# Gathers in runs of two with the state ahead of the sums, POOL's drains replaced by semaphores, and the last stage's outputs moved from ScalarE and GpSimd to VectorE

## The chip, the cores and the metric

One core of one Trainium2 chip runs the kernel. The time is the device time of the whole program in microseconds (us); lower is better. The engines are PE (TensorE, matrix products and transposes), DVE (VectorE), ACT (ScalarE), POOL (GpSimd) and SP (SyncE, which issues DMAs here). Each works through its own queue in order. They hand work on through semaphores: an instruction can raise one when it is done, and another engine waits until it has reached a value.

## The reference, cut to what matters

The input is 16 sequences ("batches" below) of 256 tokens with 128 features. Four blocks follow each other, each added to its input and normalised over the features:

```python
x = norm(x + attention_0(x))   # 16 heads of 64, a band mask, W1/silu/W2 ahead of q, k, v
x = norm(x + experts(x))       # 16 experts 128 -> 512 -> 128, every token goes to its best 4, weighted
x = norm(x + attention_1(x))   # 16 heads of 8, low-rank terms folded into the weights
x = norm(x + cell(x))          # a gated recurrent cell

def cell(x):                                  # the 16 batches are the steps in time
    for xt in x:                              # c keeps its shape (256 x 128) over the steps
        f, i = sigmoid(xt@wf.T + c@uf.T + bf), sigmoid(xt@wi.T + c@ui.T + bi)
        g = tanh(xt@wc.T + c@uc.T + bc)
        c = f*c + i*g
    return tanh(einsum("tbi,oi->tbo", x, wo) + c_final@uo.T + bo)
```

The last line matters here. The product of x with wo can be made batch by batch while the cell runs; only the term with the final c comes at the end, the same for all batches.

## The kernel before, in words

**Stages.** Stage 1 (to about 675 us) is the first attention, batch after batch, and the choice of experts. It ends each batch with eight scatters (L544): the normalised rows go into a DRAM table `xs`, ordered by expert. POOL issues them as indirect DMAs of 128 rows each, two in each of four steps. Stage 2 (to about 976 us) runs the experts over tiles of 128 rows and writes their outputs back to `xs`. Stage 3 (to about 1400 us) does, for one batch after another, everything that is left. The end (to 1445 us) adds the final state's term, the tanh and the last normalisation.

**An iteration of stage 3.** `attention_loop` calls `attention(b, par)` on PE, ACT, DVE and SP, and POOL has `outputs(b, par)`; b runs from -1 to 17. Several batches are in work at once: iteration b gathers the expert outputs of batch b+5 (POOL), weighs and sums those of b+4 (ACT, POOL), normalises b+3, makes its keys and queries for b+2, takes the maxima of the scores of b+1 (DVE), does exponentials and the products with v for b (ACT, PE), the output projection of b-1, and the cell's step for b-2. `has(b, off)` says whether batch b+off exists; so iterations -1 to 10 gather, and iterations 2 to 17 do the cell. An iteration has eight steps, p = 0 to 7. In each PE makes the scores of two heads for the exponentials (L935) and of two for the maxima (L1018); ACT takes the exponentials of 128x1024 values at once (L1183); DVE takes two maxima (L1512). In even steps PE makes the product with v (L947) and ACT copies it out (L1187).

**Gathers.** `fetch(b, par, half)` issues four indirect DMAs in a row, each fetching one row of `xs` for each of 128 partitions into `yk`. The positions of a half come into a small tile `posc` first. `outputs` calls: the power for the norms (`deviations`), four gathers, the copies of the normalised rows (`keep`), the sum of the four experts' rows (`combine`, from step 6 on, once ACT has weighed them), the cell's new state (`new_state`), the other four gathers. In stage 2 the gathers of the first batches are issued one by one, one every tile or two (`fetch_paced`).

**The cell.** At step 4 PE makes the gates f and i, at step 6 the gate g and, in the other half of the same PSUM bank (`shared(GB)`, bank 6), the product of x with wo. ACT takes the tanh of the gate (L1208) and copies that product into `xo_all` (L1209), which lets the bank go (`free0`). POOL computes the new state and adds the bias `bo2` to `xo_all` (L650). At step 7 the same bank takes PE's transposes of the newly normalised rows (L1002, L1006); they wait for `free0`. `outputs_in(c)` later puts four batches of `xo_all` back into PSUM, where the final state's term is added. In the last two iterations DVE, not POOL, computes the state (L1608 to L1612).

**Keys and queries.** At step 1 PE makes them for batch b+2, ACT and DVE split each into three bf16 parts (`parts_of`, step 2), SP stores these to DRAM and loads them back stacked; PE waits for the stack at step 0 of the next iteration.

Of the kernel before, what the change touches and what calls it, by code (L numbers as in the profile page):

```python
# [112 lines left out]
def build(nc, t, out):  # L113
    ctx = ExitStack()
    with ctx:
# [127 lines left out]
        posc = sb("posc", [128, 2, TT * TOPK // 2], u32)  # L243
# [47 lines left out]
        def rows_of(b):  # L291
# [16 lines left out]
            yk_in0 yk_in1 gates_in weighed comb_done var2_ready pow2_ready posc_ready xo_kept h_full fin_dve var3_ready pow3_ready scale_ready h_act fin_ready out_done""".split()  # L308
# [190 lines left out]
        def _(pool):  # L499
# [85 lines left out]
            def fetch(b, par, half, begin=0, end=TT * TOPK // 2):  # L585

                if has(b, 5):
                    slot, count = (par + 2) % 3, TT * TOPK // 2
                    if begin == 0:
                        need_alone(pool, f"yk_in{half}", 16 * count * (b + 5))  # L590
                        if half == 0:
                            need_alone(pool, "comb_done", b + 3)
                            g.tensor_copy(gcur[:, slot, :], gate_all[:, bass.ds(b + 5, 1), :].rearrange("q o k -> q (o k)")).then_inc(s["gates_in"], 1)
                        first = bass.ds((b + 5) * TT * TOPK + count * half, count)
                        g.tensor_copy(posc[:, half, :], pos_all[:, first]).then_inc(s["posc_ready"], 1)
                        need_alone(pool, "posc_ready", 2 * (b + 5) + (half + 1))
                    for n in range(begin, end):
                        g.indirect_dma_start(out=yk[:, slot, count * half + n, :], out_offset=None, in_=xs,  # L598
                                             in_offset=bass.IndirectOffsetOnAxis(posc[:, half, n:n + 1], 0)).then_inc(s[f"yk_in{half}"], 16)

            def fetch_paced(b, half, n, tiles):

                for k in range(TT * TOPK // 2):
                    at_tile(n + k * tiles)
                    fetch(b, b % 3, half, k, k + 1)
# [19 lines left out]
            def combine(b, par):  # L625

                if has(b, 4):
                    need_alone(pool, "weighed", 2 * (b + 5))
                    y4 = yk[:, (par + 1) % 3, :, :].rearrange("q (i k) d -> q i k d", i=TT)
                    g.tensor_tensor(y4[:, :, 0:2, :], y4[:, :, 0:2, :], y4[:, :, 2:4, :], ALU.add)  # L630
                    g.drain()
                    g.tensor_tensor(acc, y4[:, :, 0, :], y4[:, :, 1, :], ALU.add)
                    g.drain()
                    g.tensor_tensor(acc, acc, x_all[:, bass.ds((b + 4) * TT, TT), :], ALU.add).then_inc(s["comb_done"], 1)

            def new_state(b):

                if has(b, -2) and not (isinstance(b, int) and b >= B):
                    need_alone(pool, "gate_act", b - 1)
                    g.tensor_scalar(tf[:, :], tf[:, :], 1.0, 0.5, ALU.add, ALU.mult)  # L640
# [1069 lines left out]
```

## Time and profile before

| | |
|---|---|
| median of 3 runs | 1426.08 us (1421.41 to 1426.82) |
| the profiled execution, from first to last instruction (its span; the page gives no other time of its own) | 1445.1 us |
| busy: PE, DVE, ACT, POOL | 1272.4 (88%), 1014.5 (70%), 931.4 (64%), 770.7 us (53%) |
| granted TensorE clock, mean | 0.96 of full speed |
| chain that ended last | PE 60%; DVE 10%; issue 8%; ACT 7%; another core or an unknown queue 4%; DMA 3% |

The profiled execution is one of its own, taken with the hardware profiler; it took 19.0 us longer than the median of the runs. The chain is followed back from the last instruction: at each step to what released it. "Issue" is time in which an engine waited for nothing that the profile shows. "Another core or an unknown queue", called "remote" in the rows of waits, is a semaphore that changed without an instruction or DMA in the profile that fits; this program has one core. PE's ends of matmuls are modelled, not measured.

### The profile page before, as it was taken

To read this page: it belongs to the slowest core of one execution; us is meant where nothing else is said; L and a number is where in the kernel's file an instruction comes from. 1 tells how busy PE (TensorE), PEld (TensorE's weight loads), DVE (VectorE), ACT (ScalarE), POOL (GpSimd) and SP (SyncE) were. 2 spreads that over 40 slices of the span, in tenths; PEclk is the share of its full clock that TensorE was granted. 3 is DMA by queue.
4 is the path that set the end of the run, shared out by engine and by line. 5 is a ranking of instruction groups with operands and counts; after the bars stand their busy time and mean duration, and the time that the engine had idled before them with its cause. 6 is when DMAs were issued, how large, how long until landed. Compare 5 with 4: busy or idle time off the path is not lost.

```text
span 1445.1 us, 36685 instructions
## 1 busy us (share of the span) xinstructions
PE 1272.4 (88%) x9756; PEld 971.6 (67%) x9756; DVE 1014.5 (70%) x3763; ACT 931.4 (64%) x2825; POOL 770.7 (53%) x981
## 2 busy tenths in 40 slices
PE   7999999999999999984899998996787788788973
PEld 3777776777777777764899998993455455455652
DVE  2677777777777777775677776766787677678835
ACT  5878777777777778772465665653565555556644
POOL 1557777777777777775222121235466666664132
PEclk9999999999999999997899999997899989999997
DMA  9612222221112222221222223222323223222102
GB/s 340 206 60 74 73 73 73 73 73 54 47 51 72 69 71 71 73 74 58 62 71 82 77 82 90 81 79 65 80 58 78 67 53 85 58 61 64 36 1 59
DMA packets 149016, 110.98 MB, mean 77 GB/s; under 512 B 12833, under 2 KB 137249, under 8 KB 148770
## 3 DMA queue, kind: packets, MB, share of 16 engines
q1 hardware_dynamic: 139842, 92.45, 22.0%
q0 software_dynamic: 8192, 16.79, 4.1%
q8 instruction: 46, 0.75, 0.2%
q14 instruction: 72, 0.59, 0.1%
q10 hardware_dynamic: 864, 0.39, 0.1%
HBM read 47.27 MB, written 61.93 MB: 76 GB/s over the span
## 4 chain that ended last, share of the span: by engine, by line
PE 60%; DVE 10%; issue 8%; ACT 7%; another core or an unknown queue 4%; DMA 3%; SPq 3%; DVEq 3%; ACTq 1%; POOL 0%; POOLq 0%
PE psum L911 9%; PE psum L922 8%; PE psum L798 6%; PE psum L835 6%; PE psum L853 5%; PE psum L746 4%; PE psum L815 3%; PE psum L753 3%; PE psum L947 3%; PE psum L747 3%; ACT wall L1183 2%; PE psum L935 2%; PE psum L1018 2%; ACT P L1153 2%
## 5 line engine op out<-in xcount | busy, mean ns | idle before, releaser
L554 POOL TENSOR_SCALAR P<-P,rinv 128x192 f32<-128x192 f32 (+1 forms) x384 | 308.5, 816 | 158.7 <-DVE rinv L1335 151.7
L1153 ACT ACTIVATE P<-shifted,least 128x192 f32<-128x192 f32 (+1 forms) x512 | 240.2, 470 | 100.6 <-DVE least L1321 99.1
L1175 ACT ACTIVATE hid<-psum,wA 128x128 f32<-128x128 f32 x576 | 164.4, 368 | 123.8 <-PE psum L911 120.2
L1512 DVE TENSOR_REDUCE mx<-psum 128x2 f32<-128x512 f32 x256 | 165.2, 687 | 66.4 <-PE psum L1018 42.3
L1321 DVE CUSTOM_DVE_ANT_0 shifted<-psum,band 128x192 f32<-128x192 f32 (+1 forms) x512 | 168.9, 385 | 27.5 <-PE psum L798 27.2
L598 POOL DMA_INDIRECT yk<-xs,posc x128 | 125.6, 981 | 107.4 <-DVE wA L1473 57.6
L1183 ACT ACTIVATE wall<-psum 128x1024 f32<-128x1024 f32 x128 | 130.8, 1022 | 65.7 <-PE psum L935 47.5
L911 PE MATMUL psum<-xgT,wA 128*128 128x128 f32 x1152 | 156.0, 279 | 2.0 <-ACT hid L1175 1.4
L922 PE MATMUL psum<-wB,hid 128*128 128x128 f32 x1152 | 152.6, 276 | 0.0
L911 PEld LDWEIGHTS psum<-xgT,wA 128*128 128x128 f32 x1152 | 143.3, 195 | 3.2 <-ACT hid L1175 1.8
L835 PEld LDWEIGHTS psum<-ident,P 128*128 128x128 f32 x1024 | 117.6, 141 | 35.8 <-issue 29.4
L544 POOL DMA_INDIRECT xs<-x1c,pos x120 | 120.3, 1002 | 39.1 <-issue 35.1
L922 PEld LDWEIGHTS psum<-wB,hid 128*128 128x128 f32 x1152 | 140.6, 193 | 0.0
L835 PE MATMUL psum<-ident,P 128*128 128x128 f32 x1024 | 134.9, 275 | 3.6 <-POOL P L554 1.5
L798 PE MATMUL psum<-kT,qT 64*128 64x192 f32 (+1 forms) x1024 | 131.5, 375 | 0.6 <-DVE least L1321 0.6
L853 PE MATMUL psum<-PT,V 128*64 128x256 f32 (+1 forms) x1024 | 111.0, 359 | 0.7 <-DVE PT L1309 0.7
L798 PEld LDWEIGHTS psum<-kT,qT 64*128 64x128 f32 x1024 | 80.2, 186 | 38.6 <-issue 36.9
L1153 ACT ACTIVATION_READ_ACCUMULATOR P<-shifted,least 128x1 f32 x512 | 95.9, 187 | 0.0
L1473 DVE COPY wA<-wall 128x516 f32 x144 | 63.0, 437 | 41.5 <-ACT hid L1175 28.0
L1309 DVE COPY PT<-psum 128x448 f32<-128x448 f32 x128 | 79.1, 618 | 16.9 <-PE psum L853 7.3
L746 PE MATMUL psum<-hT,wg 128*128 (+1 forms) x256 | 88.9, 429 | 1.4 <-ACT kT L1110 0.9
L1476 DVE COPY wB<-wall 128x640 f32 x144 | 74.2, 515 | 20.9 <-DVE yrow L1502 1.5
(261 smaller groups left out, 2537.0 us busy)
## 6 DMA issues: line engine op xcount, KB each, us to landing
xs<-zrow SPq DMA_DIRECT2D x34, 1024.0 KB
xg<-xs SPq DMA_DIRECT2D x144, 64.0 KB, 1.8
xs<-yrow SPq DMA_DIRECT2D x144, 64.0 KB
wall<-in_wall SPq DMA_DIRECT2D x1, 8232.0 KB, 36.3
qkd<-parts SPq DMA_DIRECT2D x64, 96.0 KB
kst<-qkd SPq DMA_DIRECT2D x22, 128.0 KB
qst<-qkd SPq DMA_DIRECT2D x22, 128.0 KB
wall<-qkd SPq DMA_DIRECT2D x20, 128.0 KB
```

The source lines that it names most:

```text
L554: g.tensor_scalar(x, x, rinv[:, par, n:n + 1], None, ALU.mult).then_inc(s["pn_ready"], 1)
L746: mm(J[:, 0:N], wg[:, r * 128:(r + 1) * 128], tok, start=True, stop=True)
L798: last = mm(bk[:, c0:c0 + w], qT[64 * h:64 * h + 64, p, it * 128:(it + 1) * 128], kT[64 * h:64 * h + 64, p, 0:w], start=True, stop=True)
L835: last = nc.tensor.transpose(bk[:, c0:c0 + 128], P[:, par1, it, h, jt * 128:(jt + 1) * 128], ident[:, :])
L853: last = mm(OTB[64 * h:64 * h + 64, k * N + c0:k * N + N], V[:, jt, r * 128 + 64 * h:r * 128 + 64 * h + 64], PT[:, k, h, keys], start=(jt ...
L911: mm(up(n, f), wA[:, n % 4, f * 128:(f + 1) * 128], xgT[:, n % 4, :], start=True, stop=True).then_inc(s["up_mm"], 1)
L922: last = mm(DN[n % 2][:, 0:D], hid[:, m, f, :], wB[:, m, f * D:(f + 1) * D], start=(f == 0), stop=(f == FC - 1))
L1153: last = sc.activation(P[:, par, it, h, 0:w], shifted[:, par, it, h, 0:w], ACT.Exp, scale=-1.0, bias=least[:, par, n:n + 1], accum_out=row ...
L1175: sc.activation(hid[:, n % 4, f, :], up(n, f), ACT.Gelu, bias=wA[:, n % 4, F + f:F + f + 1]).then_inc(s["hid_ready"], 1)
L1183: sc.activation(pc[:, p % 4, :, :, :].rearrange("q h j n -> q (h j n)"), ST, ACT.Exp, scale=SCALE1).then_inc(s["exps1"], 1)
L1321: v.tensor_tensor_reduce(out=shifted[:, par, it, h, 0:w], in0=bk[:, c0:c0 + w], in1=band[:, it, 0:w], scale=-SCALE0, scalar=3.0e38, op0=AL ...
L1512: v.tensor_reduce(out=mx[:, :, h], in_=SB[(par + 1 + h) % 3].rearrange("q (i n) -> q i n", i=TT), axis=mybir.AxisListType.X, op=ALU.max).t ...
```

## The change

Five edits. (1) `outputs` issues the eight gathers of a batch in four runs of two: after the power, after the cell's state, after the sums, and, once DVE has taken the sixth maximum of the next iteration, at the end. (2) The positions and the gates' weights of a batch are copied once, ahead of everything (`rows_wanted`), into three rotating slots. (3) The state comes ahead of the sums. (4) In `combine` and `new_state` a semaphore of POOL's own takes each drain's place. (5) The product of x with wo leaves PSUM with its bias in one DVE addition at step 7; ACT's copy and POOL's addition go, and PE's `outputs_in` waits for the bank's semaphore instead of POOL's. A line with the new semaphores' names is cut here.

```diff
--- before.py
+++ after.py
@@ -240,7 +240,7 @@
         lora_b = sb("lora_b", [RANK, 4, D], c=e1)
         e1.close()
         yk = sb("yk", [128, 3, TT * TOPK, D])
-        posc = sb("posc", [128, 2, TT * TOPK // 2], u32)
+        posc = sb("posc", [128, 3, TT * TOPK], u32)
         gcur = sb("gcur", [128, 3, TT * TOPK])
         sums = sb("sums", [128, 2 * TT, D])
         acc, res2 = sums[:, 0:TT, :], sums[:, TT:2 * TT, :]
...
@@ -582,27 +582,33 @@
                 for k in range(2):
                     pool.wait_ge(s[f"ys_out{k}"], 8 * n)
 
-            def fetch(b, par, half, begin=0, end=TT * TOPK // 2):
+            def rows_wanted(b, par):
+
+                if has(b, 5):
+                    slot = (par + 2) % 3
+                    need_alone(pool, "comb_done", b + 3)
+                    g.tensor_copy(gcur[:, slot, :], gate_all[:, bass.ds(b + 5, 1), :].rearrange("q o k -> q (o k)")).then_inc(s["gates_in"], 1)
+                    g.tensor_copy(posc[:, slot, :], pos_all[:, bass.ds((b + 5) * TT * TOPK, TT * TOPK)]).then_inc(s["posc_ready"], 1)
+
+            def fetch(b, par, begin, end):
 
                 if has(b, 5):
                     slot, count = (par + 2) % 3, TT * TOPK // 2
-                    if begin == 0:
-                        need_alone(pool, f"yk_in{half}", 16 * count * (b + 5))
-                        if half == 0:
-                            need_alone(pool, "comb_done", b + 3)
-                            g.tensor_copy(gcur[:, slot, :], gate_all[:, bass.ds(b + 5, 1), :].rearrange("q o k -> q (o k)")).then_inc(s["gates_in"], 1)
-                        first = bass.ds((b + 5) * TT * TOPK + count * half, count)
-                        g.tensor_copy(posc[:, half, :], pos_all[:, first]).then_inc(s["posc_ready"], 1)
-                        need_alone(pool, "posc_ready", 2 * (b + 5) + (half + 1))
+                    need_alone(pool, "posc_ready", b + 6)
                     for n in range(begin, end):
-                        g.indirect_dma_start(out=yk[:, slot, count * half + n, :], out_offset=None, in_=xs,
-                                             in_offset=bass.IndirectOffsetOnAxis(posc[:, half, n:n + 1], 0)).then_inc(s[f"yk_in{half}"], 16)
+                        if n % count == 0:
+                            need_alone(pool, f"yk_in{n // count}", 16 * count * (b + 5))
+                        g.indirect_dma_start(out=yk[:, slot, n, :], out_offset=None, in_=xs,
+                                             in_offset=bass.IndirectOffsetOnAxis(posc[:, slot, n:n + 1], 0)).then_inc(s[f"yk_in{n // count}"], 16)
 
             def fetch_paced(b, half, n, tiles):
 
                 for k in range(TT * TOPK // 2):
                     at_tile(n + k * tiles)
-                    fetch(b, b % 3, half, k, k + 1)
+                    if half == 0 and k == 0:
+                        rows_wanted(b, b % 3)
+                    first = TT * TOPK // 2 * half + k
+                    fetch(b, b % 3, first, first + 1)
 
             def deviations(b):
 
@@ -627,35 +633,36 @@
                 if has(b, 4):
                     need_alone(pool, "weighed", 2 * (b + 5))
                     y4 = yk[:, (par + 1) % 3, :, :].rearrange("q (i k) d -> q i k d", i=TT)
-                    g.tensor_tensor(y4[:, :, 0:2, :], y4[:, :, 0:2, :], y4[:, :, 2:4, :], ALU.add)
-                    g.drain()
-                    g.tensor_tensor(acc, y4[:, :, 0, :], y4[:, :, 1, :], ALU.add)
-                    g.drain()
+                    g.tensor_tensor(y4[:, :, 0:2, :], y4[:, :, 0:2, :], y4[:, :, 2:4, :], ALU.add).then_inc(s["sum_part"], 1)
+                    need_alone(pool, "sum_part", 2 * (b + 1) + 1)
+                    g.tensor_tensor(acc, y4[:, :, 0, :], y4[:, :, 1, :], ALU.add).then_inc(s["sum_part"], 1)
+                    need_alone(pool, "sum_part", 2 * (b + 1) + 2)
                     g.tensor_tensor(acc, acc, x_all[:, bass.ds((b + 4) * TT, TT), :], ALU.add).then_inc(s["comb_done"], 1)
 
             def new_state(b):
 
                 if has(b, -2) and not (isinstance(b, int) and b >= B):
                     need_alone(pool, "gate_act", b - 1)
-                    g.tensor_scalar(tf[:, :], tf[:, :], 1.0, 0.5, ALU.add, ALU.mult)
-                    g.tensor_scalar(ti[:, :], ti[:, :], 1.0, None, ALU.add)
-                    g.drain()
-                    g.tensor_tensor(c2[:, :], c2[:, :], tf[:, :], ALU.mult)
-                    g.tensor_tensor(tg[:, :], tg[:, :], ti[:, :], ALU.mult)
-                    g.drain()
+                    g.tensor_scalar(tf[:, :], tf[:, :], 1.0, 0.5, ALU.add, ALU.mult).then_inc(s["gated_part"], 1)
+                    g.tensor_scalar(ti[:, :], ti[:, :], 1.0, None, ALU.add).then_inc(s["gated_part"], 1)
+                    need_alone(pool, "gated_part", 4 * (b - 2) + 2)
+                    g.tensor_tensor(c2[:, :], c2[:, :], tf[:, :], ALU.mult).then_inc(s["gated_part"], 1)
+                    g.tensor_tensor(tg[:, :], tg[:, :], ti[:, :], ALU.mult).then_inc(s["gated_part"], 1)
+                    need_alone(pool, "gated_part", 4 * (b - 2) + 4)
                     g.tensor_tensor(c2[:, :], c2[:, :], tg[:, :], ALU.add).then_inc(s["scan_done"], 1)
-                if has(b, -2):
-                    need_alone(pool, f"free{GB[0]}", tally[GB[0]].before(b, GB[1] + 1))
-                    xo = xo_all[:, bass.ds((b - 2) * TT, TT), :]
-                    g.tensor_tensor(xo, xo, bo2[:, :].rearrange("q (o d) -> q o d", o=1).to_broadcast([128, TT, D]), ALU.add).then_inc(s["xo_kept"], 1)
 
             def outputs(b, par):
+                rows_wanted(b, par)
                 deviations(b)
-                fetch(b, par, 0)
+                fetch(b, par, 0, 2)
                 keep(b)
+                new_state(b)
+                fetch(b, par, 2, 4)
                 combine(b, par)
-                new_state(b)
-                fetch(b, par, 1)
+                fetch(b, par, 4, 6)
+                if has(b, 5):
+                    need_alone(pool, "max_done", H1 * (b + 2) + 6)
+                fetch(b, par, 6, 8)
 
             def combine_ahead(b, n):
 
@@ -1056,7 +1063,7 @@
 
             def outputs_in(c):
 
-                need(pe, "xo_kept", 4 * (c + 1))
+                need(pe, f"free{GB[0]}", tally[GB[0]].before(4 * c + 5, GB[1] + 1))
                 if c == 0:
                     need(pe, "exps1", 8 * B)
                 if c in (1, 2):
@@ -1206,7 +1213,6 @@
                     if p == 6 and has(b, -2):
                         need_full(act, b, GB)
                         sc.activation(tg[:, :], shared(GB)[:, 0:N], ACT.Tanh, bias=gcol[:, 2:3]).then_inc(s["gate_act"], 1)
-                        sc.activation(xo_all[:, bass.ds((b - 2) * TT, TT), :].rearrange("q i d -> q (i d)"), shared(GB)[:, N:2 * N], ACT.Copy).then_inc(s[f"free{GB[0]}"], 1)
                     if p == 5 and has(b, 1):
                         maxima_row(b, TMA, (par + 1) % 3, 0)
                     if p in (5, 6) and has(b, 3) and has(b, 4):
@@ -1604,6 +1610,10 @@
 
                         for k in range(3):
                             parts_of(b, k)
+                    if p == 7 and has(b, -2):
+                        need(dve, "gate_act", b - 1)
+                        v.tensor_tensor(xo_all[:, bass.ds((b - 2) * TT, TT), :], shared(GB)[:, N:2 * N].rearrange("q (i d) -> q i d", i=TT),
+                                        bo2[:, :].rearrange("q (o d) -> q o d", o=1).to_broadcast([128, TT, D]), ALU.add).then_inc(s[f"free{GB[0]}"], 1)
                     if p == 7 and isinstance(b, int) and b >= B:
                         dve.wait_ge(s["gate_act"], b - 1)
                         v.scalar_tensor_tensor(tf[:, :], tf[:, :], 1.0, c2[:, :], ALU.add, ALU.mult)
```

## Rows read from the trace of the kernel before

**Rows 1.** Windows, gathering iterations (last, sum of twelve): length, busy PE to POOL, clock, DMA.

```profile
1267.13:1294.30 27.17, 21.78 (x178) 14.34 (x182) 18.50 (x59) 15.08 (x32) 17.23 (x24) 0.87 0.26 65
sum 313.64, PE 240.13 PEld 154.09 DVE 225.35 ACT 173.96 POOL 191.46; mean PE 20.01 PEld 12.84 DVE 18.78 ACT 14.50 POOL 15.95
```

**Rows 2.** Windows: the two iterations after those, step 1 to step 1.

```profile
1294.30:1316.85 22.55, 19.37 (x175) 13.46 (x174) 18.94 (x58) 15.08 (x32) 11.94 (x17) 1.00 0.27 67
1316.85:1339.43 22.58, 19.44 (x175) 13.60 (x174) 19.23 (x58) 13.47 (x25) 7.94 (x12) 1.00 0.24 56
```

**Rows 3.** The chain of stage 3 (985 to 1400 us), shares by line.

```profile
by line: another core or an unknown queue 14.4%; PE psum L947 9.1%; issue 8.9%; ACT wall L1183 8.5%; PE psum L935 8.2%; PE psum L1018 5.9%; DVE mx L1512 3.8%; ACT yk L1229 3.4%; PE psum L1034 2.1%; PE psum L974 2.1%; DMA qst<-qkd 2.0%; DMA 
```

**Rows 4.** Waits, 1000 to 1400 us: who for whom, us, times, longest.

```profile
ACT oTc L1187 <- remote: 32.0, 12, 4.3
DVE mx L1512 <- remote: 16.6, 10, 3.5
```

**Rows 5.** Time line of POOL: start us, us, instruction, [idle before <-releaser].

```profile
1236.08 0.72 POOL L634 TENSOR_TENSOR sums<-sums,x_all 128x256 f32<-128x256 f32 x1 [0.23 <-issue]
...
1240.40 0.73 POOL L650 TENSOR_TENSOR wall<-wall,bo 128x256 f32 x1
...
1242.08 1.54 POOL L598 DMA_INDIRECT yk<-xs,posc  x1 [0.82 <-POOL posc L595]
...
1246.43 0.94 POOL L598 DMA_INDIRECT yk<-xs,posc  x1 [0.30 <-issue]
...
1251.95 1.03 POOL L598 DMA_INDIRECT yk<-xs,posc  x1 [0.82 <-POOL posc L595]
1253.29 0.96 POOL L598 DMA_INDIRECT yk<-xs,posc  x1 [0.30 <-issue]
...
1255.80 0.94 POOL L598 DMA_INDIRECT yk<-xs,posc  x1 [0.30 <-issue]
```

**Rows 6.** Time line of PE in the same iteration.

```profile
1244.54 1.07 PE L947 MATMUL psum<-wall,v 128*32 128x256 f32 x16 [0.24 <-DVEq L1596]
...
1258.89 0.38 PE L1002 MATMUL psum<-ident,x2c 128*128 128x128 f32 x2
1259.11 0.38 PE L1006 MATMUL psum<-ident,x3c 128*128 128x128 f32 x2
1260.73 1.03 PE L935 MATMUL psum<-qst,kst 128*128 128x256 bf16 x4 [1.25 <-ACT wall L1183]
```

**Rows 7.** Time line of ACT in the same iteration.

```profile
1248.34 0.38 ACT L1187 ACTIVATE oTc<-psum 128x256 f32<-128x256 f32 x1 [2.97 <-remote]
...
1254.93 0.38 ACT L1187 ACTIVATE oTc<-psum 128x256 f32<-128x256 f32 x1 [1.13 <-remote]
1257.87 0.47 ACT L1208 ACTIVATE tg<-psum,gcol 128x256 f32<-128x256 f32 x1 [2.55 <-remote]
1258.24 0.38 ACT L1209 ACTIVATE wall<-psum 128x256 f32 x1
```

**Rows 8.** Time line of POOL in stage 1: one pair of scatters.

```profile
500.25 1.09 POOL L544 DMA_INDIRECT xs<-x1c,pos  x1 [0.66 <-issue]
501.64 0.96 POOL L544 DMA_INDIRECT xs<-x1c,pos  x1 [0.30 <-issue]
```

**Rows 9.** The chain of stage 1 (60 to 660 us), shares by line.

```profile
by line: PE psum L798 14.2%; PE psum L835 13.7%; PE psum L853 12.3%; issue 9.6%; PE psum L815 7.7%; PE psum L746 7.5%; PE psum L753 6.5%; PE psum L747 5.2%; ACT P L1153 3.7%; DVE shifted L1321 3.3%; DVE OT L1313 1.9%; DVE hot L1358 1.1%; DV
```

**Rows 10.** The chain in the first iteration without gathers: start us, us, what.

```profile
1328.62 7.42 DMA wall<-qkd
```

**Rows 11.** Time line of DVE in the iteration of rows 5 to 7.

```profile
1242.61 1.28 DVE L1512 TENSOR_REDUCE mx<-psum 128x2 f32<-128x512 f32 x2
...
1247.46 0.42 DVE L1540 TENSOR_TENSOR sums<-psum,x_all 128x256 f32<-128x256 f32 x1 [0.25 <-issue]
...
1259.38 0.29 DVE L1594 TENSOR_TENSOR otok<-psum,dinv 128x32 f32<-128x32 f32 x2
```

**Rows 12.** The chain at the last state: start us, us, what.

```profile
1413.52 0.42 DVE tf L1609
```

More of the change, by code:

```diff
@@ L307, in build @@
             qkd_out stk zeros_out nm_ready x2_ready x2_kept x3_ready x3_kept gate_act scan_done
-            yk_in0 yk_in1 gates_in weighed comb_done var2_ready pow2_ready posc_ready xo_kept h_full fin_dve var3_ready pow3_ready scale_ready h_act fin_ready out_done""".split()
+            yk_in0 yk_in1 gates_in weighed sum_part comb_done gated_part var2_ready pow2_ready posc_ready h_full fin_dve var3_ready pow3_ready scale_ready h_act fin_ready out_done""".split()
         s = {n: sem(n) for n in names}
```

## The prediction, made blind

> **What bounds the kernel now.** I read the page's chain first, then the chain stretch by stretch, then the windows of single iterations, and at last the time lines of ACT, PE and POOL side by side. The changed code runs in the third stage (985 to 1400 us). There the chain's largest entry is no engine: 14.4% of 415 us, some 60 us, is waiting for "another core or an unknown queue" [rows 3]. The waits view shows who waits: ACT before its copy of O (32.0 us in 12 waits) and VectorE before its row maxima (16.6 us in 10), both put down to "remote", that is, to no releaser that the profile found [rows 4]. There is only one core, so I looked for what else happens then. In one iteration, POOL issues four gathers from 1242.08 to 1247.37 and four more from 1251.95 to 1256.74 [rows 5]. PE's products for O are over at 1245.61 [rows 6], yet ACT, which waits for nothing else, starts its copy at 1248.34, 0.97 us after the first run of gathers ends [rows 7]. In the second run ACT idles 1.13 us before the copy and 2.55 us before the tanh, which starts 1.13 us after that run's end [rows 7]. So PE's signals reach the other engines late while a run of gathers is in flight, and are let go about 1 us after its last one.
>
> What this costs: the twelve iterations that gather take 313.64 us from step 1 to step 1, 26.14 each [rows 1]. The first one with no gathers takes 22.58 [rows 2]; in the one before it the second run of the last gathering iteration still falls (22.55). The ceiling for everything that can be won from the gathers is thus 12 x (26.14 - 22.58) = 42.7 us. The iteration without gathers is bound elsewhere: its chain holds 7.42 us of landing of the stacked keys and queries [rows 10], a path that starts in steps 1 and 2 and ends at the next step 0.
>
> **The change part by part.**
>
> *Runs of two.* Loss of a run of four by these rows: 1248.34 - 1245.61 = 2.73 us for the first, 1.13 + 2.55 = 3.68 us for the second, together 6.4 us an iteration. What would a pair lose? A pair lasts 2.35 us (500.25 to 502.60) [rows 8]. The first run cut after two would end at 1244.43 and let the signal go 0.97 us later, at 1245.40, before the products end: loss 0. The second cut after its second gather (ends 1254.25 [rows 5]) would keep the 1.13 us, which ended with that gather, and drop the 2.55: loss 1.13. Mean 0.57 a pair, four pairs 2.3 us an iteration. Ends: stage 1 issues its scatters in just such pairs, and no unknown queue stands in its chain [rows 9], so 0 from below; from above a pair costs half of a run of four, 1.6. I take 0.57, from the rows of the same place, and keep both ends.
>
> Now the iteration. 26.14 - 6.4 + 2.3 = 22.0 would be under the 22.58 of the landing path, so that path is next. The third and fourth pairs fall into steps 0 to 3, where that path begins, so I add their price to it, 22.58 + 2 x 0.57 = 23.7; the first two pairs (steps 4 to 7) hide beside it. Twelve iterations gain 12 x (26.14 - 23.7) = 29.3 us.
>
> One rule speaks against all this. The row: ACT starts 2.73 us after the products that it waits for, with a run of gathers in flight [rows 5 to 7]. The Trainium skill (SBUF — State Buffer, "Who interferes with whom") says that a DMA never contends with a compute engine and that PE and ACT never wait on anyone. By that rule how gathers are grouped is worth nothing, and only the exchange of engines below is left, 1431 us, as in the second rival. The rows disagree with it as far as signals go; whether PE itself stops they can't say.
>
> *The wait before the last pair.* POOL now waits for VectorE's sixth maximum of the next iteration. Queued behind: that pair, the two small copies for the next batch, the power for the next norms. Step 2's maxima end at 1242.61 + 1.28 = 1243.89, a pair and its issue gap take 2.65, and the power's input can't come before the sums begin at 1247.46 [rows 11]: 0.9 us to spare. The rows gathered last land by 1247.5; ACT weighs that half after its copy for the outputs (1258.24 [rows 7]): 10 us to spare. Price 0; if that cover went, the norms' end and with it steps 6 and 7 would be late by what is missing.
>
> *State first, combine later.* The state's five operations last from 1236.80 to 1240.40, 3.6 us [rows 5]. Combine, now behind them and behind a pair (2.65), ends at 1236.80 + 6.25 = 1243.05 instead of 1236.80; VectorE reads the sums at 1247.46 [rows 11]. Cover 4.4 us, price 0. The state is ready earlier; PE reads it at step 4 either way.
>
> *No drains; one copy of eight positions in place of two of four.* Waits on POOL's own semaphores take the drains' place. All of it is POOL's time under the same 4.4 us cover. No row prices such a wait after arithmetic; four in an iteration would have to cost over 1 us each to matter. Price 0.
>
> *The output's evacuation.* Gone: ACT's copy, 0.38 us [rows 7], and POOL's add, 0.73 us [rows 5], in each of 16 batches; added: one VectorE add of 128x256 from PSUM. Its like, the residual add, takes 0.42 us [rows 11]. Its place matters more. ACT let bank 6 go in step 6, at 1258.62, and PE's transposes into that bank began at 1258.89 [rows 6]; now VectorE lets it go in step 7, after the scaling that ends at 1259.67 [rows 11], so at about 1260.1. The two transposes (0.6 us) then end at 1260.7, and PE's next step began at 1260.73, held by ACT [rows 6]. ACT in turn is 0.38 earlier. So between -0.4 and +1.2 us an iteration (1260.1 against 1258.89); I take +0.3, because with fewer late signals ACT comes earlier and VectorE's new place then decides. It stands in 16 iterations, 9 of those that gather and the 7 after: 4.8 us. In the very last one the add stands before VectorE's part of the final state, which is on the chain [rows 12]: 0.4 us. PE's wait before the output products changes its semaphore and costs nothing.
>
> **Sum.** -29.3 + 4.8 + 0.4 = -24.1 us. The profiled execution took 1445.1 us (its span, 19.0 over the median of the three runs; the page gives nothing around it), so it would take 1421.0. I carry the difference over unscaled: 1426.1 - 24.1 = 1402.
>
> **The rivals.**
> 1. *Pairs cost nothing.* The iteration falls to the landing path's 22.58, as in stage 1 where pairs leave no trace [rows 9]; for it speaks that the granted clock, 0.87 in the last gathering iteration [rows 1], is 1.00 in the two gather-light ones [rows 2]. Against it: 1.13 us was lost while only two gathers of a run had been issued [rows 7]. 42.7 less, with the exchange at nothing: 1384.
> 2. *Runs of two are not what it gets, or not what counts.* The third pair ends when the sixth maximum is about to come, so third and fourth may merge into a run of four: 2 x 0.57 + 3.2 = 4.3 us lost an iteration in place of 2.3, which makes it 25.7 (23.7 + 2.0) without the add. Or each gather costs its share whatever the run. Both, with the add, leave about the old iteration: 1426 to 1431. For it: by these rows the third pair may last until 1243.05 + 2.65 = 1245.7, and the maxima of step 2 end at 1243.89, so the fourth could follow at once. Against it: the state waits only for the tanh not for the weighing that combine waits for, and may start earlier than combine does now, which moves the third pair forward.
> 3. *VectorE's add holds bank 6 (slower).* PE does its work in order; if its transposes at step 7 wait for VectorE, the whole next step 0 waits. Price 1.2 us in 16 iterations, 19.2 us: 1446 with the last add, if the pairs give nothing. It decides from 0.45 us an iteration on (7.2 us in all). Against it: VectorE is 18.5 of 27.2 us busy [rows 1], and PE idled 1.25 us there for ACT anyway [rows 6].
>
> **How the numbers follow.** Forecast 0.48; rival 1 0.22; rival 2 0.18; rival 3 0.12. Half a per cent, 7.1 us, is about what a measurement of this kernel tells from no change. Forecast and rival 1 are faster by more than that: 0.70. Rival 2 is no change: 0.18. Rival 3 is slower: 0.12. The range reaches from 1382, just under the ceiling, to 1429, in rival 2, and leaves out rival 3 and under half of rival 2, 0.20; the forecast's own range is 1390 to 1412, from the ends of the pair's price that stay inside it (a pair at 0.2 or at 1.0).
>
> **What would show it.** Right: in the chain of the third stage the unknown queue falls from 14% to about 5%; the gathering iterations take about 24 us; PE's granted clock there rises; in the time line of POOL the gathers stand in twos with other work or a wait between them. Wrong: the same 26 us with gathers in twos (rival 2), or PE idle at step 7 before its transposes for VectorE's add (rival 3). If ACT's waits for no known releaser vanish and the time doesn't move, my account of what the iteration is bound by is wrong.

## The result, and the profile after

The changed kernel takes 1418.8 us (median of 10 runs, 1416.2 to 1420.6) against 1426.4 us before (10 runs): ratio 0.9945, 95% interval 0.9927 to 0.9963, so 7.6 us or half a per cent faster. In a later session (e9 below) it was 1418.4 against 1428.0, ratio 0.9928 [0.9902, 0.9955]. The forecast was 1402: the direction is right, the gain is a third of the 24.1 us that I worked out. Times here and below are medians of repeated runs; one run of e12, 4455.6 us where its other five took 1410.4 to 1413.5, is left out of its median.

The page of the changed kernel starts with a span of 1418.8 us. The time recorded for that same execution is 1420.6, some 1.8 us more than its span, and lies at the upper end of the kernel's ten runs. The first trace of before (1445.1) lay above all ten of its own, of which the slowest took 1433.7:

```profile
span 1418.8 us, 36700 instructions
PE 1263.7 (89%) x9756; PEld 972.9 (69%) x9756; DVE 1022.9 (72%) x3779; ACT 926.9 (65%) x2809; POOL 761.8 (54%) x949
```

The chain of the third stage (985 to 1400 us) of the changed kernel, shares by line, to be held against [rows 3]:

```profile
by line: DMA qst<-qkd 14.6%; DMA wall<-qkd 9.2%; SPq L454 7.8%; DMA qkd<-parts 7.8%; issue 6.6%; SPq L439 6.1%; DVE mx L1518 4.0%; SPq L456 3.7%; PE psum L1025 3.6%; PE psum L942 3.3%; DVE parts L1585 2.4%; PE psum L981 2.2%; PE psum L954 1
```

The unknown queue, 14.4% before, is gone altogether. What leads is the landing path, which I had put second: the store of the parts (`qkd<-parts`, issued at L439), SyncE's load issues (L454, L456) and the landing of the stacked operands (`qst` or `wall` from `qkd`; `wall` is the name of one of the three operand buffers). These six entries are 49% of the chain. The iterations, step 1 to step 1, in the windows view of the changed kernel (columns as in [rows 1]; the twelve that gather, summed by the view in a call of their own, and the second one after, which answers to [rows 2]):

```profile
1174.20:1197.37 23.17, 19.44 (x179) 13.55 (x182) 19.62 (x60) 15.09 (x32) 16.10 (x21) 1.00 0.32 76
1197.37:1221.81 24.44, 21.32 (x178) 14.00 (x182) 19.07 (x60) 15.29 (x32) 17.80 (x23) 0.93 0.29 73
...
1290.52:1313.04 22.52, 19.83 (x180) 13.95 (x177) 19.72 (x59) 13.27 (x23) 5.51 (x9) 1.00 0.25 56
...
sum 285.06, PE 227.39 PEld 152.16 DVE 230.56 ACT 172.52 POOL 183.37; mean PE 18.95 PEld 12.68 DVE 19.21 ACT 14.38 POOL 15.28
```

285.06 / 12 = 23.76 us an iteration, against 26.14 in [rows 1]; I had forecast 23.7 plus 0.3 for the exchange of engines. So each number that I set against the first trace came out: 1445.1 - 24.1 = 1421.0, and the trace after spans 1418.8. But 1445.1 was not what the kernel before usually takes, and the agreement turns out to be an accident.

In VectorE's and PE's time lines at step 7 stands what rival 3 described. VectorE, then PE:

```profile
1214.11 0.42 DVE L1615 TENSOR_TENSOR wall<-psum,bo 128x256 f32 x1 [0.21 <-issue]
```

```profile
1214.67 0.43 PE L1009 MATMUL psum<-ident,x2c 128*128 128x128 f32 x2 [1.39 <-DVE wall L1615]
1214.94 0.38 PE L1013 MATMUL psum<-ident,x3c 128*128 128x128 f32 x2
1215.28 0.63 PE L942 MATMUL psum<-qst,kst 128*128 128x256 bf16 x4
```

PE does wait for VectorE's addition, 1.39 us here and 15.1 us in 11 waits over the stage. Before, it waited at the next product instead [rows 6]. Neither is much on the path when the landing is later: VectorE's addition takes 2.2 us of the 415 that the chain of the stage adds up to.

And the gathers: the third and fourth pair stand apart in some iterations (1.24 us of waiting for the sixth maximum between them) and merge in others. Here is such a merged run of four in POOL's time line of the changed kernel, with ACT's and PE's beside it:

```profile
1199.94 1.24 POOL L601 DMA_INDIRECT yk<-xs,posc  x1
1201.49 0.96 POOL L601 DMA_INDIRECT yk<-xs,posc  x1 [0.30 <-issue]
1202.75 0.94 POOL L601 DMA_INDIRECT yk<-xs,posc  x1 [0.30 <-issue]
1203.99 0.94 POOL L601 DMA_INDIRECT yk<-xs,posc  x1 [0.30 <-issue]
```

```profile
1202.20 1.07 PE L954 MATMUL psum<-wall,v 128*32 128x256 f32 x16 [0.36 <-DVEq L1602]
```

```profile
1203.33 0.38 ACT L1194 ACTIVATE oTc<-psum 128x256 f32<-128x256 f32 x1 [0.43 <-PE psum L954]
```

PE's products end at 1203.27 and ACT's copy starts 0.06 us later, in the middle of the run. In [rows 5 to 7] the same copy came 2.73 us late. So a run of four does not by itself hold signals back.

### The profile page after: what moved, and what is told of

The parts are those of the page before. It is cut to its first block, busy times and chain, and to the rows that moved or that the text cites. A ratio compares the mean times of both kernels' runs of the same rounds, so it can differ in the third digit from the quotient of the medians.

```text
span 1418.8 us, 36700 instructions
## 1 busy us (share of the span) xinstructions
PE 1263.7 (89%) x9756; PEld 972.9 (69%) x9756; DVE 1022.9 (72%) x3779; ACT 926.9 (65%) x2809; POOL 761.8 (54%) x949
## 4 chain that ended last, share of the span: by engine, by line
PE 24%; DMA 10%; SPq 7%; DVE 6%; issue 3%; DVEq 2%; ACT 1%; ACTq 0%
PE psum L918 9%; PE psum L929 8%; DMA qst<-qkd 4%; DMA wall<-qkd 3%; SPq L454 2%; DMA qkd<-parts 2%; SPq L439 2%; DVE mx L1518 1%; SPq L456 1%; PE psum L906 1%; PE psum L1025 1%; PE psum L942 1%; DVE parts L1585 1%; PE psum L981 1%; PE psum L954 1%
## 5 line engine op out<-in xcount | busy, mean ns | idle before, releaser
L601 POOL DMA_INDIRECT yk<-xs,posc x128 | 128.7, 1006 | 122.4 <-DVE wA L1479 64.8
L860 PEld LDWEIGHTS psum<-PT,V 128*64 128x64 f32 x1024 | 68.9, 138 | 31.1 <-issue 9.1
```

The source lines that it names most:

```text
L601: g.indirect_dma_start(out=yk[:, slot, n, :], out_offset=None, in_=xs, in_offset=bass.IndirectOffsetOnAxis(posc[:, slot, n:n + 1], 0)).the ...
L860: last = mm(OTB[64 * h:64 * h + 64, k * N + c0:k * N + N], V[:, jt, r * 128 + 64 * h:r * 128 + 64 * h + 64], PT[:, k, h, keys], start=(jt ...
```

## The experiments

Two theories stood at the start, A and B below; after the first four runs the question became what a gather costs by its place (P). All were timed in five rounds except e13 and e14, which are traces alone. Each ratio is to runs of before in the same session; their medians lay between 1426.4 and 1428.0 us, and the gains named below are against these.

| kernel | median us | ratio to before, 95% |
|---|---|---|
| e1 before again | 1427.7 | 0.9992 [0.9974, 1.0009] |
| e2 gather edits alone | 1424.0 | 0.9972 [0.9957, 0.9988] |
| e3 exchange alone | 1420.6 | 0.9948 [0.9929, 0.9967] |
| e4 changed, runs of four | 1423.9 | 0.9969 [0.9954, 0.9983] |
| e5 before, no POOL addition | 1420.6 | 0.9945 [0.9927, 0.9964] |
| e6 before, copy by VectorE | 1424.0 | 0.9982 [0.9969, 0.9995] |
| e7 run of eight behind the sums | 1415.9 | 0.9924 [0.9900, 0.9948] |
| e8 changed, no wait for the maximum | 1417.6 | 0.9937 [0.9916, 0.9958] |
| e9 changed again | 1418.4 | 0.9928 [0.9902, 0.9955] |
| e10 run of eight again | 1415.7 | 0.9908 [0.9882, 0.9935] |
| e11 run of eight in the landing | 1426.6 | 0.9991 [0.9971, 1.0011] |
| e12 no gathers in the stage | 1411.0 | 0.9883 [0.9853, 0.9913] |
| e16 addition behind the run | 1424.8 | 0.9968 [0.9948, 0.9987] |

### The kernel before, traced again

No edit. 

> The kernel before, unchanged, for its profile and the spread of its times. Theory A (the traced execution of before was not the usual one: what late signals cost differs from execution to execution, and the trace that I subtracted from held about 20 us more of it than the median): this trace has a span of 1420 to 1432 us, gathering iterations of 24.2 to 25.2 us in the mean where the first trace had 26.14, and ACT's and VectorE's waits for no known releaser in the third stage add up to 15 to 35 us in place of 48.6. Theory B (the trace was the usual execution, a profile of this kernel just takes longer, and the change gave some 17 us back elsewhere): span 1440 to 1450 again, iterations of 26 us, 45 us or more of such waits.

> The kernel before, unchanged, a third trace. If the late signals of the first trace are rare: span 1420 to 1433 us, gathering iterations of 24.2 to 24.8 us, no wait for a releaser that the profile doesn't know in the third stage. If they come every few executions: 1440 or more, with such waits.

> The same, a fourth trace of the kernel before, with the same two readings as for the third.

Theory A holds in the span and the iterations, and was wrong on one point: it expected 15 to 35 us of late signals in a usual trace. There are none. The three traces span 1425.8, 1422.5 and 1425.0 us, their twelve gathering iterations take 293.79, 293.20 and 292.90 us (24.48, 24.43, 24.41 each), and none has a wait for an unknown releaser in the stage. The second trace's chain of the third stage and its waits of the two instructions of [rows 4], in their kinds:

```profile
by line: DMA qst<-qkd 15.5%; DMA wall<-qkd 9.6%; SPq L454 7.9%; DMA qkd<-parts 7.7%; issue 6.6%; SPq L439 5.8%; PE psum L1018 3.9%; SPq L456 3.6%; PE psum L935 3.6%; DVE mx L1512 3.2%; DVE parts L1579 2.8%; PE psum L974 2.7%; PE psum L947 2
```

```profile
DVE mx L1512 <- PE psum L1018: 35.4, 32, 4.3
...
PE psum L935 <- ACT wall L1183: 10.6, 13, 1.2
...
ACT oTc L1187 <- PE psum L947: 6.4, 15, 0.9
```

The chain of the kernel before is led by the same entries as that of the changed one, in nearly the same shares. ACT's copy, put down to "remote" for 32.0 us in [rows 4], waits 6.4 us for PE. The windows view's sum over these twelve iterations:

```profile
sum 293.79, PE 228.90 PEld 153.03 DVE 229.84 ACT 175.32 POOL 189.88; mean PE 19.08 PEld 12.75 DVE 19.15 ACT 14.61 POOL 15.82
```

313.64 - 293.79 = 19.85 us: the first trace's excess (19.0 us over the median, 19.3 over this trace's span) stands in its gathering iterations. What held its signals is not known. Every other trace of this study, of before and of all variants, is free of such waits.

### The two halves of the change

e2 is the changed kernel with ACT's copy and POOL's addition back and VectorE's addition gone:

```
+ sc.activation(xo_all[...], shared(GB)[:, N:2 * N], ACT.Copy).then_inc(s[f"free{GB[0]}"], 1)
+ g.tensor_tensor(xo, xo, bo2[...], ALU.add).then_inc(s["xo_kept"], 1)   # end of new_state
- v.tensor_tensor(xo_all[...], shared(GB)[:, N:2 * N]..., bo2..., ALU.add)...
```

> The changed kernel with the outputs' evacuation of before (ACT's copy and GpSimd's addition; VectorE's addition gone). Theory A: the exchange costs 0.3 us an iteration as forecast, so 4 to 5 us less than the changed kernel, 1413 to 1416; the gathering iterations 23.4 us in place of 23.8. Theory B (the gain was given back, above all by VectorE's addition holding the bank): 1400 to 1406. Rival: the exchange is worth nothing or gains, because the transposes' wait lies beside the landing path: 1417 to 1424.

e3 makes the opposite edit to the kernel before. 

> The kernel before with the exchange of engines alone: gathers in runs of four, combine ahead of the state, drains, all as before. Theory A: 1427 to 1432, the forecast's +5 us and nothing else. Theory B: 1440 or more. Rival (the exchange is worth nothing): 1424 to 1428.

Theories A and B missed here; e2 comes out at the upper edge of what its rival expected, and e3 below all three. The exchange, to which I had given a loss of 5.2 us, gains 7.3 by itself; the gather edits, to which I had given 29.3, gain 3.9. The two add up to 11.2, more than the 7.6 to 9.6 of the whole change, so they may win in part the same time.

SyncE's issues and the landing marks in the traces tell where each half gains. Over nine iterations from about 1035 to 1255 us, counted from store to store, before takes 24.35 us (mean of its three later traces); 7.71 of it is the landing of the stack and 7.25 the stretch from there to the next store. e2 takes 23.84 with a landing of 7.16 and that stretch as before (7.21). e3 takes 23.86: its landing is nearly as before (7.58), the stretch behind it is 0.21 shorter (7.04), and the loads start 0.25 sooner after the stores. So the gather edits shorten the landing, and the exchange mostly the rest.

### Runs of four in the changed kernel

```
 fetch(b, par, 0, 4); keep(b); new_state(b); combine(b, par); fetch(b, par, 4, 8)
```

> The changed kernel with its gathers in runs of four (four before the state and the sums, four after them; no wait for the sixth maximum): state first, no drains and VectorE's addition stay. If the runs' length is what counts (theories A and B): the late signals are back, and the time is that of before or a few us above, 1424 to 1432, with 15 us or more of waits for no known releaser in the third stage. Rival (the order of the state or the missing drains is what gained): 1416 to 1421, as the changed kernel, and no such waits.

1423.9 us, 5.1 over the changed kernel (timed in another session; by the ratios to before, 3.4 to 5.9): at the edge of what A and B expected in time, but without one late signal. Runs of four cost by something else. In the same nine iterations the trace of e4 takes 0.38 us more each than the two of the changed kernel, and its landing is 0.38 longer (7.54 against 7.16).

### What of the exchange gains

e5 is the kernel before without POOL's addition at the end of `new_state`; its outputs lack the bias. 

> The kernel before with GpSimd's addition of the output's bias left out (the bias is missing from the outputs; ACT's copy stays, and PE waits for that copy). Theory P (place: a gather costs by what part of the landing path it falls on; the addition stood ahead of the second run of four and pushed its end into the stores and load issues of the stacked operands): most of the gain of the exchange is here already, 1419 to 1423, and the stores of the parts land 0.2 us sooner in the mean. Theory Q (ACT's 0.38 us in step 6 is what gained): 1426 to 1429, no change.

e6 replaces ACT's copy in step 6 by `v.tensor_copy(xo_all[...], shared(GB)[:, N:2 * N])` in step 7. 

> The kernel before with ACT's copy made by VectorE in step 7 instead, GpSimd's addition kept where it was. Nothing is left out. Theory P: 1426 to 1430, since GpSimd has as much to do as before. Theory Q: 1419 to 1422, as with the whole exchange; ACT's late starts at steps 7 and 0, for which PE waited 10.6 + 14.4 us, are gone.

Both parts gain: 5.8 us from POOL's addition, 2.4 from ACT's copy (the sum, 8.2, is e3's 7.3 within the intervals). Neither P nor Q is the whole of it. PE's waits of the third stage (1000 to 1400 us) in its trace, who for whom, us, times, longest, are

```profile
PE psum L1002 <- DVE wall L1608: 15.0, 11, 1.4
...
PE psum L935 <- ACT wall L1183: 2.6, 5, 1.2
```

so the 10.6 us for ACT's exponentials have shrunk, and a longer wait for VectorE stands in their place. That wait comes ahead of the one for the stack, and this second wait is shorter: in the nine iterations named above PE's longest wait around the landing is 1.5 to 2.0 us in the mean in the six traces that keep ACT's copy (e1, e13, e14, e2, e5, e16) and 0.6 to 1.2 in the eight that have VectorE at step 7 (e3, e6, e4, e7 to e10 and the first trace of the changed kernel). Of the eight, e3 and e6 have landings nearly as long as before's, and waits of 0.9 and 1.05. Between the landing and the next store the granted clock is below 1.00 in 18 of the 54 iterations of the six and in 8 of the 72 of the eight (3 of 18 in e3 and e6). Such a stretch takes 7.9 and 7.6 us, and 6.9 and 6.8 where the clock is 1.00. So PE's wait for VectorE, which I had priced as a loss, probably is part of the gain. No run tests this by itself.

e16 then takes nothing away and only moves the addition behind the second run:

```
 new_state(b)
 fetch(b, par, 1)
+add_bias(b)      # wait for free0, xo += bo2
```

> The kernel before with GpSimd's bias addition moved behind the second run of four: nothing is taken from GpSimd, nothing is left out, only the run stands 0.7 us earlier. Theory P (place): the gain of leaving the addition out is here too, 1420 to 1424, with the stores of the parts at 1.65 us in most iterations where they took 2.0. Theory W (GpSimd simply has less to do without the addition): no gain, 1426 to 1429.

It gains 3.3 us, just outside what P expected (1420 to 1424) but clear of W, so place is part of it, and the rest of e5's 5.8 may be POOL's own time or chance (the intervals overlap). One thing that the place changes shows in the traces. POOL's and SyncE's time lines of the second trace of before:

```profile
1228.97 1.18 POOL L650 TENSOR_TENSOR wall<-wall,bo 128x256 f32 x1
1230.09 0.19 POOL L595 COPY posc<-pos_all 128x4 uint32 x1
1231.10 1.06 POOL L598 DMA_INDIRECT yk<-xs,posc  x1 [0.83 <-POOL posc L595]
```

```profile
1229.81 2.58 SPq L439 DMA_DIRECT2D qkd<-parts  x4
```

And of e16:

```profile
1201.63 1.06 POOL L598 DMA_INDIRECT yk<-xs,posc  x1 [0.83 <-POOL posc L595]
```

```profile
1201.01 2.58 SPq L439 DMA_DIRECT2D qkd<-parts  x4
```

The second run begins 1.29 us behind the first store issue with the addition ahead of it, 0.62 us without. The chains' pieces for the store, of the second trace of before and of e16 (start us, us, from the third of the four issues to the landing):

```profile
1231.79 2.63 DMA qkd<-parts
...
1255.78 2.62 DMA qkd<-parts
```

```profile
1179.40 2.27 DMA qkd<-parts
...
1202.98 2.26 DMA qkd<-parts
```

0.36 us less in these iterations. Over the seven traces that keep POOL's order of before (three of before itself, e3, e5, e6, e16), from the last nine iterations that gather or follow one, 25 runs start about 1.29 us behind the first issue and 23 of these have the store landing 2.0 us or more after the last issue; 23 start 0.62 us behind it, and 19 of these take 1.62 to 1.71. Six of those nine iterations have the late start in a trace of before, so 0.38 us each would be 2.3 of e16's 3.3 us. That the gain stands in the stores is not shown. In e16's own trace the twelve iterations take 290.62 us, 2.7 less than before's mean, but one store takes 3.35 us and three others 1.86 to 2.11, so the nine stores take 1.96 in the mean, as before (1.93, 1.93 and 1.99). Of this group only e3 has clearly shorter stores in the mean (1.68).

### One run of eight, and where it stands

e7 puts all eight gathers behind the state and the sums; e11 puts them ahead of both and of `keep`, behind the positions and the power (cut here):

```
 e7:   keep(b); new_state(b); combine(b, par); fetch(b, par, 0, 8)
 e11:  fetch(b, par, 0, 8); keep(b); new_state(b); combine(b, par)
```

> The changed kernel with all eight gathers in one run, behind the state and the sums and with no wait in it. Theory P: the run starts about 19 us after step 1, when the stacked operands have nearly landed, so the landing falls from 7.2 to 6.6 us, but its last gathers fall on the next stores; gathering iterations of 23.0 to 23.4 us, 1408 to 1416. Theory L (the run's length costs, as I predicted: 6.4 us for two runs of four, so 7 us or more for a run of eight): iterations of 27 us and more, 1450 or above.

> The kernel with one run of eight gathers behind the sums once more, beside the changed kernel on the same chip. Theory P (place): 2 to 4 us under the changed kernel, 1414 to 1417, landing 6.8 to 7.0 us. If the two can't be told apart by their times, the gain of the longer run over pairs is not shown, only that it costs nothing.

> The changed kernel with one run of eight gathers ahead of everything else, so that it begins about 11 us after step 1 and six or seven of the eight start while the stacked operands are on their way. The nine traces so far give a landing of 6.82 us with no gather in it, 7.18 with two and 7.58 with four, 0.19 us a gather. Theory P: 6.82 + 6.5 x 0.19 = 8.05 us of landing, 0.85 us an iteration more than the changed kernel, 1427 to 1432. Theory L (the length): the same time as with the run of eight behind the sums, since the length is the same. If the late copies of the states' operands or sums cost something too, it is slower still, and the landing tells the part that is the gathers'.

Length costs nothing here, place does. The run of eight behind the sums takes 1415.7 us, 2.7 under the changed kernel beside it (runs of 1413.6 to 1416.6 against 1416.5 to 1419.4), and is the fastest version that does all the work; the same run in the landing takes 1426.6. From the landing marks of each trace I took the time from the end of SyncE's last load issue to the last byte of the stack, and counted the gathers that start between 2.5 us before that issue and 1.5 us before that byte. In eleven traces, eleven iterations each: no gather 6.86 us (31 iterations), two 7.18 (35), four 7.57 (53); the other two had one and three. All fifteen traces without the first of before and e11 give 6.80, 7.18 and 7.61. Three pieces of the chain, of before (second trace, four gathers), the changed kernel (two) and e10 (none), from the last issue's start:

```profile
1239.00 8.02 DMA wall<-qkd
...
1233.46 7.62 DMA wall<-qkd
...
1038.04 6.95 DMA qst<-qkd
```

The law does not go on as e11 was expected to show: six gathers gave 7.43 (9 iterations), not 8.05. That is 0.6 us over none, and e11 is 10.9 us slower than e10; 12 x (7.56 - 6.89) = 8.0 us of it is landing by these traces' means. In the nine iterations the landing is 0.47 us longer than in e10, the stretch behind it 0.64, and the loads start 0.34 sooner after the stores; so the state and the sums, which come later in e11, may cost as much as the landing. The chain of the run of eight behind the sums (e10):

```profile
by line: issue 12.2%; DVE mx L1513 9.5%; DVEq L1593 5.7%; DMA wall<-qkd 5.2%; DMA qst<-qkd 5.1%; DMA qkd<-parts 3.8%; DVEq L1520 3.7%; SPq L454 3.6%; PE psum L949 2.7%; DVE st L84 2.5%; PE psum L1020 2.4%; PE psum L937 2.2%; SPq L439 2.2%; 
```

The landing path no longer leads alone. Of its six entries, 49% in the changed kernel, the five shown here come to 20%, and VectorE's four (the maxima with 9.5%, then 5.7, 3.7 and 2.5) to 21.

### The wait for the sixth maximum

e8 drops the wait ahead of the last pair. 

> The changed kernel without GpSimd's wait for the sixth maximum ahead of the last pair; the third and the fourth pair become a run of four. Theory P: that run lies between the landing and the next stores, so the last pair leaves SyncE's issues and the stores alone (2.72 and 1.88 us go to 2.6 and 1.7): 1414 to 1418. Theory L: the run of four brings late signals back, 1424 to 1431.

1417.6, not to be told from the changed kernel. Its runs of four between the landing and the next stores cost nothing, and the wait's price of 0 stands.

### The changed kernel again, and the ceiling

> The changed kernel once more, unchanged, beside the next three on the same chip, for its spread and a second trace. Both theories: 1417 to 1420, gathering iterations of 23.6 to 23.9 us, landing 7.1 to 7.3 us.

As expected: 1418.4, and 286.21 us for the twelve iterations.

e12 leaves out all gathers of the stage. 

> The changed kernel with the eight gathers of each third-stage iteration left out (the rows weighed there are old ones), all else the same. It measures the ceiling that I took to be 42.7 us from the first trace. Theory P: the gathering iterations fall to the others' 22.5 us, 12 x (23.75 - 22.5) = 15 us under the changed kernel, 1402 to 1406, 21 to 25 under before; landing 6.5 to 6.9 us. Theory B, were the late signals the usual thing: 1383 to 1390.

The sum over its twelve iterations, and its chain of the third stage:

```profile
sum 278.59, PE 224.28 PEld 151.26 DVE 231.74 ACT 174.15 POOL 92.34; mean PE 18.69 PEld 12.61 DVE 19.31 ACT 14.51 POOL 7.70
...
by line: issue 12.8%; DVE mx L1513 9.9%; DVEq L1593 6.9%; DMA qst<-qkd 5.0%; DVEq L1520 4.1%; DMA wall<-qkd 3.3%; DVE st L84 3.0%; SPq L454 3.0%; PE psum L948 3.0%; DMA qkd<-parts 2.8%; PE psum L1019 2.2%; PE psum L936 2.1%; PE psum L1035 2
```

It takes 1411.0 us, 23.22 an iteration. Both readings expected too much: 17 us under the kernel before is all that there is to win from the gathers, and the changed kernel beside it is 7.4 us above that. Without gathers VectorE's maxima are the largest entry of an engine in the chain here too (9.9%).

## Why the prediction was wrong, point by point

**What bounds the stage.** I took the late signals for the bound and the landing path for the next in line. Wrong: the landing path binds before and after. The late signals were there in that execution, but in none of the three other traces of the same kernel.

**The step that failed: runs of two.** "Loss of a run of four by these rows ... together 6.4 us an iteration", and from it the gain of 29.3 us. The gather edits alone gave 3.9 us (e2), and pairs in place of fours with all else kept 5.1 (e4 against the changed kernel). In place of held signals stands a longer landing: 7.2 us with a pair in it, 7.6 with a run of four, 0.4 us in each of twelve iterations, 4.8 in all, as the traces of e4 and the changed kernel show too. The waits were read rightly and stood for one execution. The page had a warning that I named and passed by: its span was 19.0 us over the median and 18.3 over the slowest of the runs shown, and then "I carry the difference over unscaled" took from the usual time what was in the unusual trace.

**The ceiling.** 42.7 us was 12 x (26.14 - 22.58); it is 17 (e12). Rival 1, pairs free and 1384 us, was out of reach.

**The exchange of engines.** Forecast +5.2 us, measured -7.3 (e3). I was right on the mechanism: VectorE holds the bank and PE's transposes wait 1.39 us for it. But I priced that wait as if it stood on the path, and ACT's copy and POOL's addition as if both were hidden. POOL's addition decided when the second run of gathers starts beside the parts' store (1.29 us after its first issue, or 0.62), and leaving it out gave 5.8 us (e5); how much of that is the store's remains open. ACT's copy, which I had at -0.38 us an iteration inside a sum of +0.3, gives 2.4 us in all (e6), probably because PE's wait for VectorE shortens the one for the stack and the granted clock falls less often. Rival 3's condition came true without its price.

**The steps at price 0.** The wait for the maximum costs nothing (e8). State first, combine later, and the drains were not tried one by one; e4 keeps them with runs of four and is 3.3 us slower than e3, which has the old order, with intervals that overlap, so they may cost a little.

**Slips in the working.** The first run's second gather ended at 1244.88 in that trace, not at 1244.43, so a signal let go 0.97 us later would have cost 0.24 us and not 0. Rival 1's sum gives 1383.4, and a pair at 0.2 gives 1393, not 1390. None of these moves the forecast by more than a few us.

**The rule weighed.** By the first trace I set aside what the Trainium skill (SBUF — State Buffer, "Who interferes with whom") says, that DMAs don't contend with compute engines. In the usual execution the trace agrees: ACT's copy follows PE by 0.06 us with gathers in flight. What the gathers do lengthen is another DMA, from 6.86 to 7.57 us. For that the Trainium skill has a rule too (DMA: Bandwidth & Descriptors, "Queues, rings and completion order"): each of the 16 DMA engines takes turns between the queues that have work for it. The landings agree with it, though not in proportion, as six gathers show.

**What would show it.** The unknown queue did fall, from 14% to nothing, and the iterations took 24 us; both signs that I had named as proof came. The unknown queue's share would have fallen without the change as well, and the iterations were already at 24.4 us. A trace of the changed kernel alone could not have told that.

## What to carry to other kernels

Before a saving is read from a profile, hold the profiled execution's span against the runs: where it lies outside them, its excess is in some stage, and what that stage shows belongs to that execution until a second trace has it too. On a loop that a chain of DMAs binds, transfers issued by another engine cost by the part of the chain that they fall into, so move them to the part that is computing, in one run if need be. An instruction that is hidden itself can still set when the next transfer starts, and a wait that looks like a loss can take time off a longer one behind it.

## What the runs showed of the hardware

A landing that comes late can cost twice. PE's time line of the second trace of before, at the step that waits for the stack, in two iterations that follow each other, and the windows view of those two stretches:

```profile
1172.76 0.61 PE L1018 MATMUL psum<-wall 128*128 128x256 bf16 x4 [1.79 <-DMA wall<-qkd]
...
1174.17 0.70 PE L974 MATMUL psum<-x2T,cwqk 128*128 128x256 f32 x2
...
1197.51 1.03 PE L1018 MATMUL psum<-kst,qst 128*128 128x256 bf16 x4 [2.83 <-DMA qst<-qkd]
...
1200.07 1.22 PE L974 MATMUL psum<-x2T,cwqk 128*128 128x256 f32 x2
```

```profile
1197.40:1202.60 5.20, 5.09 (x20) 3.40 (x21) 1.79 (x5) 1.61 (x3) 4.41 (x7) 0.50 0.01 2
...
1172.60:1176.00 3.40, 3.24 (x24) 2.52 (x24) 2.14 (x6) 1.28 (x2) 2.48 (x4) 1.00 0.00 0
```

After 1.79 us of idleness PE goes on at a granted clock of 1.00 (2.4 GHz), after 2.83 us at 0.50 (1.2 GHz), and the same four products take 1.03 instead of 0.61 us. That iteration is 26.09 us long, the other eleven of that trace 24.3 in the mean. The length of that one wait doesn't settle it: in the third trace of before PE goes on at 1.00 after 2.37 us (at 1120.09) and at 0.57 after 2.05 us (at 1193.54). In the changed kernel eight of the last nine gathering iterations show 1.00, in the second trace of before four of nine.
